# Another order of the head, and the first sequence's reciprocals as a bit guess and two squares on three engines

### What is the reference?

```python
h = (hidden - mu) * rsqrt(var + LN_EPS) * ln_g + ln_b
query, keys, values = lin(h, Wq, bq), lin(h, Wk, bk), lin(h, Wv, bv)
qw = exp(lin(query, Wqa, bqa) * scale)
qw = qw / cumsum(qw, axis=1)
pooled_query = cumsum(qw * query, axis=1)
mixed_keys = pooled_query * keys
kw = exp(lin(mixed_keys, Wka, bka) * scale)
kw = kw / cumsum(kw, axis=1)
pooled_keys = cumsum(kw * mixed_keys, axis=1)
return pooled_keys * values
# around it:
x = x + ga * attention(layernorm(x) * (1 + ca) + sa)
h = layernorm(x) * (1 + cb) + sb
x = x + gb * feed_forward(h)      # 25 tiles of 128 hidden rows
```

### What does the change do?

For the first sequence `sum_and_invert` (a running sum, then VectorE's reciprocal) is replaced. The sum now goes to PSUM. ScalarE reads its bits as an integer and writes the negated ones plus an offset as bits of a first guess of 1/sum; VectorE multiplies guess and sum (`test`); ScalarE makes two squares of linear terms of that product; VectorE multiplies the weighed values, which GpSimd made from the guess, by the two quadratics.

The order changes too. The projections' order becomes q, k, v, qa, ka, and v's weights are rounded earlier. In HEAD, ka0 and ka1 stand next to each other, and v1 comes behind them. The modulation's shift, scale and gate products (`sb`, `cb`, `gb`) move from behind x1 to behind the second sequence's z1, into another bank. `split_q` goes between VectorE's second layer-norm statistics. The first sequence's mixed values are no longer added to x ahead of the transposes: TensorE transposes x early, adds the transposed mixed values in the same bank, and GpSimd adds them to `xT` later.

```diff
-PROJ = {"q": 0, "k": 1, "qa": 2, "v": 3, "ka": 4}
+PROJ = {"q": 0, "k": 1, "v": 2, "qa": 3, "ka": 4}
-HEAD += [(1, n) for n in ("z0", "z1", "k0", "k1")] + [(0, n) for n in ("v0", "v1", "ka0", "ka1")]
+HEAD += [(1, n) for n in ("z0", "z1", "k0", "k1")] + [(0, n) for n in ("v0", "ka0", "ka1", "v1")]
...
@@ GpSimd @@
             def mix_first_values(c):
-                v, x = qkv[0][:, 0, 0, c], xT[:, 0, c]
-                mark(pool.tensor_tensor(v, v, qkv[0][:, 1, 0, c], ALU.mult))
-                settle()
-                pool.tensor_tensor(x, x, v, ALU.add).then_inc(x1_first, 1)
+                v = qkv[0][:, 0, 0, c]
+                pool.tensor_tensor(v, v, qkv[0][:, 1, 0, c], ALU.mult).then_inc(mixed_first, 1)
+            def add_mixed(k):
+                pool.tensor_tensor(xT[:, k, cols(0)], xT[:, k, cols(0)], qkv[0][:, 0, k, :],
+                                   ALU.add).then_inc(x1_first, 1)
-            def weigh(nth, x, m, c=slice(0, S)):
+            def weigh(nth, x, m):
                 pool.wait_ge((qprod, kprod)[x], m + 1)
-                pool.wait_ge(inverted, nth)
+                pool.wait_ge(tested, nth)
...
-            for m in range(KD):
-                query_product(0, m)
+            query_product(0, 0)
             weigh(1, 0, 0)
+            query_product(0, 1)
+            weigh(2, 0, 1)
             for k in range(KD):
                 split_z(k)
-            weigh(2, 0, 1)
             mix_first_keys()
             split_mixed()
             weight_low(0, 0)
-            for m in range(KD):
-                key_product(0, m)
-            weight_low(1, 1)
+            key_product(0, 0)
             weigh(3, 1, 0)
+            key_product(0, 1)
+            weigh(4, 1, 1)
             for m in range(KD):
                 split_q(1, m)
-            for c in HALF:
-                weigh(4, 1, 1, c)
             pool.wait_ge(pooled, 3)
...
@@ TensorE @@
+                elif kind == "x" and b == 0:
+                    if m == 0:
+                        pe.wait_ge(xT_in, 16)
...
+                    pe.wait_ge(mixed_first, m + 1)
+                    pe.wait_ge(mixed_second, m + 1)
...
             for g in HEAD[:-1]:
                 group(*g)
-                if g == (0, "x1"):
-                    modulation(["sb", "cb", "gb"], wmod_in, bank[0])
+                if g == (1, "z1"):
+                    pe.wait_ge(group_out, OUT[0, "q1"])
+                    modulation(["sb", "cb", "gb"], wmod_in, bank[1])
...
@@ ScalarE @@
+            def guess(nth, m):
+                act.wait_ge(summed, nth)
+                act.activation(run[:, m, :].bitcast(mybir.dt.int32), sum_ps(m)[:].bitcast(mybir.dt.int32), ACT.Copy,
+                               scale=-1.0, bias=FLIP).then_inc(guessed, 1)
+            def squares(nth, m, to):
+                act.wait_ge(tested, nth)
+                if nth == KD:
+                    act.wait_ge(scaled_once, 1)
+                for n, out in enumerate((to, sum_ps(m))):
+                    ins = act.activation(out[:], sum_ps(m)[:], ACT.Square, scale=ROOT, bias=quad_bias[:, n:n + 1])
+                ins.then_inc(squared, 1)
...
             out_of(0, "qa0")
-            proj_high(PROJ["ka"])
-            normalize(1, range(NT))
+            normalize(1, range(0, 2))
             out_of(0, "qa1")
+            guess(1, 0)
+            normalize(1, range(2, 3))
+            guess(2, 1)
+            for m in range(KD):
+                squares(m + 1, m, bank[0])
+            normalize(1, range(3, 4))
             out_of(0, "k0")
             for k in range(KD):
                 out_of(1, f"z{k}")
-            for s in range(LEAD - 1):
-                weight_high(s, s)
+            weight_high(0, 0)
+            take_modulation()
             for k in range(KD):
                 out_of(1, f"k{k}")
-            weight_high(LEAD - 1, LEAD - 1)
             for m in range(KD):
                 mixed_high(0, m)
...
                 out_of(*g)
+                if g == (0, "ka1"):
+                    for m in range(KD):
+                        guess(KD + m + 1, m)
+                    for m in range(KD):
+                        squares(KD + m + 1, m, bank[2 + m])
+                    weight_high(1, 1)
...
@@ VectorE @@
-            def sum_and_invert(m, weights):
-                idle = group_bank(0, f"{weights}{m}")
+            def sum_up(m, weights):
                 dve.wait_ge(group_out, OUT[0, f"{weights}{m}"])
-                total = mark(dve.tensor_tensor_scan(run[:, m, :], ew[:, m, :], idle[:], 0.0, ALU.add, ALU.bypass))
-                settle(total)
-                dve.reciprocal(run[:, m, :], run[:, m, :]).then_inc(inverted, 1)
+                dve.tensor_tensor_scan(sum_ps(m)[:], ew[:, m, :], sum_ps(m)[:], 0.0,
+                                       ALU.add, ALU.bypass).then_inc(summed, 1)
+            def test(nth, m):
+                dve.wait_ge(summed, nth)
+                dve.wait_ge(guessed, nth)
+                dve.tensor_tensor(sum_ps(m)[:], run[:, m, :], sum_ps(m)[:], ALU.mult).then_inc(tested, 1)
+            def scale_weighed(nth, m, squares):
+                dve.wait_ge(squared, nth)
+                dve.wait_ge(weighed, nth)
+                dve.scalar_tensor_tensor(out=run[:, m, :], in0=squares[:], scalar=(ROOT * QUADRATICS[0][1]) ** 2,
+                                         in1=run[:, m, :], op0=ALU.add, op1=ALU.mult).then_inc(scaled_once, 1)
+                dve.wait_ge(scaled_once, nth)
+                dve.scalar_tensor_tensor(out=run[:, m, :], in0=sum_ps(m)[:], scalar=(ROOT * QUADRATICS[1][1]) ** 2,
+                                         in1=run[:, m, :], op0=ALU.add, op1=ALU.mult).then_inc(inverted, 1)
...
             for m in range(KD):
-                sum_and_invert(m, "qa")
+                sum_up(m, "qa")
             for m in range(KD):
-                pool_weighed(m + 1, m, "qa", 0)
+                test(m + 1, m)
+            for m in range(KD):
+                scale_weighed(m + 1, m, bank[0])
+                pool_weighed(m + 1, m + 1, m, 0)
```

More of the change, by code:

```diff
@@ L42 @@
 LN_EPS = 1e-5
+FLIP = 2.0 ** 31
+LEAD_TERM = 0.0007243295904538804
+QUADRATICS = ((2.93667777, 4.03499107), (7.68832223, 2.49376163))
+ROOT = LEAD_TERM ** 0.25
 QK_SCALE = 1.0 / D ** 0.5
@@ L107, in adaln_block @@
         ident = sb("ident", [P, P])
+        quad_bias = sb("quad_bias", [P, len(QUADRATICS)])
         neg_half = sb("neg_half", [P, NT])
@@ L163, in adaln_block @@
         ga_taken, bvga_ready, pooled, x1_first = (sem(n) for n in ("ga_taken", "bvga_ready", "pooled", "x1_first"))
+        mixed_first, mixed_second = sem("mixed_first"), sem("mixed_second")
         gb_ready, mixed_values = sem("gb_ready"), sem("mixed_values")
@@ L177, in adaln_block @@
         inverted, weighed = sem("inverted"), sem("weighed")
+        summed, guessed, tested, squared, scaled_once = (
+            sem(n) for n in ("summed", "guessed", "tested", "squared", "scaled_once"))
         shifted, exp_ready, comb_ready = sem("shifted"), sem("exp_ready"), sem("comb_ready")
@@ L219, in adaln_block, with sum_ps @@
         chosen = side_ps[:, D:D + NT * E].rearrange("p (t e) -> p t e", t=NT)
+        def sum_ps(m):
+            return bank[HEAD_BANK[0, "qa"] + m]
         def h_ps(t):
@@ L282, in _ @@
             pool.memset(neg_half[:], -0.5)
+            for n, (real, _) in enumerate(QUADRATICS):
+                mark(pool.memset(quad_bias[:, n:n + 1], -ROOT * real))
             pool.memset(prob[:, :, E:E + 1], -1.0)
@@ L347, in split_mixed @@
                 pool.tensor_tensor(mxl[:, 0, :], qkv[0][:, 1, 0, :], mxh[:, 0, :], ALU.subtract).then_inc(mk_split[0], 1)
-            def weigh(nth, x, m, c=slice(0, S)):
+            def weigh(nth, x, m):
                 pool.wait_ge((qprod, kprod)[x], m + 1)
-                pool.wait_ge(inverted, nth)
-                pool.tensor_tensor(run[:, m, c], run[:, m, c], qkv[0][:, x, m, c], ALU.mult).then_inc(weighed, 1)
+                pool.wait_ge(tested, nth)
+                pool.tensor_tensor(run[:, m, :], run[:, m, :], qkv[0][:, x, m, :], ALU.mult).then_inc(weighed, 1)
             def split_z(k):
@@ L368, in _ @@
             inverse_std(0, 2, of_batch[1])
-            proj_low(PROJ["qa"])
+            for name in ("v", "qa", "ka"):
+                proj_low(PROJ[name])
             inverse_std(1, 2, of_batch[1])
-            for name in ("v", "ka"):
-                proj_low(PROJ[name])
             pool.wait_ge(ga_taken, 1)
@@ L403, in _ @@
                 query_product(1, m)
-            weight_low(2, 2)
+            for s in range(1, 3):
+                weight_low(s, s)
+            pool.wait_ge(group_done, NTH[0, "x1"])
+            pool.wait_ge(mixed_second, KD)
+            for k in range(KD):
+                add_mixed(k)
             for s in range(STEPS):
@@ L493, in _ @@
                         (1, "k0"): (group_out, OUT[1, "z0"]), (1, "k1"): (group_out, OUT[1, "z1"]),
```

(80 more changed lines are left out.)

### Where does the old version spend its time?

The page is one execution under the profiler, slowest core; times in us unless marked ns, Lnnn a source line. Parts: engine busy times, 40 slices in busy tenths (PEclk is TensorE's granted clock), DMA queues, the critical chain, the costliest instruction groups (busy, mean ns, idle before and its releaser), DMA issues.

```text
span 291.7 us, 3767 instructions
## 1 busy us (share of the span) xinstructions
PE 268.9 (92%) x1180; PEld 217.8 (75%) x1180; DVE 197.1 (68%) x335; ACT 145.0 (50%) x234; POOL 138.7 (48%) x106
## 2 busy tenths in 40 slices
PE   3888799599998699999999999999999999999994
PEld 2866486498786587888787888878888888888883
DVE  2998939843879998899766677455454454545542
ACT  4568457233533268843553838554445544454420
POOL 1468859770550645657544345434543455434500
PEclk9979789859999799999999999999999999999999
DMA  7950002001147263473555234345555446545101
GB/s 229 394 226 0 2 11 98 1 12 44 54 117 195 90 170 101 137 222 93 181 161 178 103 110 137 112 158 190 175 180 162 142 149 177 176 146 183 53 2 72
DMA packets 18352, 37.52 MB, mean 129 GB/s; under 512 B 2944, under 2 KB 4736, under 8 KB 18208
## 3 DMA queue, kind: packets, MB, share of 16 engines
q1 hardware_dynamic: 17424, 35.95, 39.5%
q10 hardware_dynamic: 912, 1.38, 1.4%
HBM read 36.20 MB, written 1.11 MB: 128 GB/s over the span
## 4 chain that ended last, share of the span: by engine, by line
PE 63%; DVE 17%; POOL 7%; ACT 4%; issue 4%; DMA 3%; SPq 0%; DVEq 0%; ACTq 0%; POOLq 0%
PE bank L433 20%; PE bank L434 19%; PE bank L442 19%; DVE run L1008 2%; PE bank L470 2%; DMA cwide<-crows 1%; DMA xtok<-in_x 1%; DVE act_l L1155 1%; DVE bank L1143 1%; POOL run L353 1%; DVE bank L1148 1%; DVE run L962 1%; POOL rstd L294 1%; DVE xT L1165 1%; ACT ew L734 1%
## 5 line engine op out<-in xcount | busy, mean ns | idle before, releaser
L304 POOL TENSOR_TENSOR wl<-stage,wh 128x768 fp32r<-128x768 f32 x50 | 95.6, 1911 | 115.6 <-ACT wh L668 115.6
L433 PE MATMUL bank<-hh,wh 128*128 128x512 f32 x200 | 80.2, 401 | 3.6 <-POOL wl L304 2.7
L434 PE MATMUL bank<-hh,wl 128*128 128x512 f32 x200 | 78.8, 394 | 0.0
L782 ACT ACTIVATE act_h<-bank 128x512 fp32r<-128x512 f32 x50 | 30.0, 599 | 83.6 <-DVE bank L1148 77.0
L442 PE MATMUL bank<-hl,wh 128*128 128x512 f32 x196 | 60.8, 392 | 0.0
L1143 DVE TENSOR_TENSOR bank<-bank,cwide 128x512 f32<-128x512 f32 x44 | 30.7, 697 | 33.7 <-PE bank L442 32.1
L1155 DVE TENSOR_TENSOR act_l<-bank,act_h 128x512 fp32r<-128x512 f32 x50 | 34.2, 683 | 24.0 <-ACT act_h L782 23.9
L433 PEld LDWEIGHTS bank<-hh,wh 128*128 128x128 f32 x200 | 38.3, 191 | 13.3 <-POOL wl L304 3.7
L434 PEld LDWEIGHTS bank<-hh,wl 128*128 128x128 f32 x200 | 38.3, 191 | 7.5
L442 PEld LDWEIGHTS bank<-hl,wh 128*128 128x128 f32 x196 | 37.1, 189 | 7.9
L668 ACT ACTIVATE wh<-stage 128x768 fp32r<-128x768 f32 x50 | 42.1, 841 | 0.0
(11 more groups left out here) (149 smaller groups left out, 296.8 us busy)
## 6 DMA issues: line engine op xcount, KB each, us to landing
stage<-in_tiles SPq DMA_DIRECT2D x50, 384.0 KB, 3.3
cwide<-crows SPq DMA_DIRECT2D x40, 128.0 KB, 3.5
cwide<-crows SPq DMA_DIRECT2D x8, 224.0 KB, 3.4
cwide<-crows SPq DMA_DIRECT2D x8, 192.0 KB, 3.6
qkv<-in_aw SPq DMA_DIRECT2D x5, 256.0 KB, 5.5
cwide<-crows SPq DMA_DIRECT2D x8, 160.0 KB, 3.5
xT<-in_xT SPq DMA_DIRECT2D x1, 1024.0 KB, 10.7
outT<-xT ACTq DMA_DIRECT2D x4, 256.0 KB, 2.8
```

What stands on the lines that cost most here:

```text
L304: pool.tensor_tensor(wl[:, r % RING, :], stage[:, r % STAGE, 0:WCOLS], wh[:, r % RING, 0:WCOLS], ALU.subtract).then_inc(wl_ready, 1)
L433: pe.matmul(out, wts_h[k], x_h[k], start=first and k == 0, stop=False)
L434: pe.matmul(out, wts_l[k], x_h[k], start=False, stop=False)
L782: act.activation(act_h[:, r % 3, :], u_ps[r % len(u_ps)][:], ACT.Copy).then_inc(acth_ready, 1)
```

### How fast was the old version?

| quantity | before |
| --- | --- |
| median time | 291.68 us |
| time of the profiled execution | 293.65 us |
| its span | 291.7 us |
| PE busy | 268.9 us (92%) |
| DVE busy | 197.1 us (68%) |
| ACT busy | 145.0 us (50%) |
| POOL busy | 138.7 us (48%) |
| mean granted TensorE clock | 0.959 |
| reciprocals of 128x512 (L1008) | 4, together 13.4 us |

### What did the forecast say?

The prediction took TensorE to bound the kernel from about 64 us and a chain over four engines to pace the head; +4.5 - 2.3 - 0.5 = +1.7 us gave 293.4 us, range 288.8 to 296.5.

### What happened to the run time?

Slower: a run takes 4.0% more time than it did.

The changed kernel takes 304.39 us (median of 4 runs, 303.89 to 304.73) against 292.27 us of the kernel before in the same comparison: a ratio of 1.0398, 95% interval 1.0358 to 1.0438. It is 12.1 us slower, and outside the range that was forecast. The profiled execution took 304.73 us, with a span of 302.9 us.

The account below looks back on a forecast made before the run.

Parts of the forecast that it names:

- The part after 64 us is bound by TensorE and untouched: Whole kernel from about 64 us on: TensorE bounds it, and the change leaves that part alone.
- From the first query sum to the second pooled query 1 to 1.5 us are saved: Head, first round of reciprocals: the replacement saves only some 1 to 1.5 us, which does not reach the mixed keys.
- The first key weights come 4.5 us later, at most 5: Head, up to the first key weights: late second-batch keys delay ScalarE's rounding of mixed keys; 4.5 us later (2 to 5).
- The late transposes: Head, second batch: its last normalization stands behind guesses and squares on ScalarE, so transposes come about 4 us later.
- 4.91 us of modulation: Head, TensorE: the modulation's 24 matmuls, 4.91 us, stand ahead of the second batch's keys.
- the half clock: Head, TensorE: the moved modulation runs at the half clock that followed the idle stretch before.
- 2.3 us are won behind x1: Between x1 and the first normalized tile: modulation gone; its 4.91 us covered over 3 us anyway, so about 2.3 us won.
- 0.5 us is left from the second round: Second reciprocals, shorter by 2 to 3 us: GpSimd mixes only after splitting late second-batch queries, leaving 0.5 us.
- The strongest way to the faster side: TensorE's clock is full before the moved modulation ends: it costs 2.9 us, second round keeps 2.5 us, kernel takes 289 us.

### Why the time went up, and where the prediction failed

The main cause is the new order of the lists. In the head every engine works through a fixed list, and the second batch's pieces are filler between those of the first sequence. The new lists put this filler behind the reciprocals' steps on ScalarE (last normalization, z, q) and the modulation ahead of the second batch's keys on TensorE, while TensorE's list still has the filler's matmuls ahead of what the first sequence needs. So the first sequence waits for filler that was itself held back by the first sequence's own steps.

The changed kernel itself shows it best. With the new reciprocals kept and three places of its lists altered (the modulation back behind x1, the second batch's z taken out ahead of the first squares, and its q ahead of the second squares) it took 297.61 us, a ratio of 1.0148 to the kernel before, where the change had 1.0398: 2.5 of the 4.0% are order. With VectorE's old reciprocals put back and only the new order left, the kernel was still 3.6% slower than before by its ratio (302.79 us; the kernel before had a median of 293.81 us beside it), though there TensorE waited for GpSimd's splits, 3.49 and 3.15 us, and not for ScalarE. With the new reciprocals alone, in the old order, it was 1.75% slower (297.09 us; 293.30 us beside it). The two parts alone make more than both together, so they are not independent. The 1.5% that the three alterations leave is about what the new reciprocals cost in the old order, but that it is their share is not shown.

The Trainium skill says on the page "PSUM — Partial Sum Buffer", section "Engine vs sequencer instructions", that the queues of ScalarE, VectorE and GpSimd are strict first-in-first-out and that matmuls start and complete in program order. The trace agrees: in the changed kernel TensorE was idle for 4.59 us and for 4.23 us, each time for one piece in ScalarE's list.

The forecast was a sum of +4.5, -2.3 and -0.5 us; measured were +6.8 us up to the first key weights (the start of ScalarE's exp for them), +5.1 us from there until x1 was ready (VectorE's last statistics of it), and -1.3 us from there to the router's logits. Point by point:

- *The part after 64 us is bound by TensorE and untouched.* Right to within 1.4 us: just ahead of the router's logits 0.8 us was lost (the last section says how), and from them to the end the difference grows only from 10.6 to 11.2 us.
- *From the first query sum to the second pooled query 1 to 1.5 us are saved, and they do not reach the mixed keys.* The second holds, the first was too large: the sum starts at 25.33 us (25.08 before) and the second pooled query ends at 36.75 us (36.83 before), so only 0.3 us was saved. The mixed keys were then rounded at 46.16 us, 9 us later than that.
- *The first key weights come 4.5 us later, at most 5.* The mechanism was right, the size too small: 6.8 us. The late transposes, 4.91 us of modulation and the half clock were all in the forecast. The term that was too small is that of the transposes: they ended 6.2 us later (35.44 us, 29.24 before) and not 4. The two key groups behind the modulation took 5.2 us, mostly at 1.2 GHz. With the modulation alone put back behind x1 the key weights came 5.2 us earlier, and the kernel took 300.88 us.
- *2.3 us are won behind x1, as the modulation is gone from there.* The size was near: from x1 to ScalarE's first high part of the normalized tile it took 3.8 us and not 5.9 us, so 2.1 us came, of which 0.8 us was lost again before the logits (the last section says how). But the move is not what brought them: with the modulation put back behind x1, the same stretch took 3.7 us. The modulation had been dear there (5.12 us) since TensorE had idled and run at 1.2 GHz; behind a busy TensorE it took 2.74 us and was all but hidden by statistics and normalization.
- *0.5 us is left from the second round, since GpSimd's mixing sets x1.* This is the step that failed most, with the wrong sign: key weights to x1 took 20.7 us, where the kernel before took 15.6. GpSimd was done at 62.54 us, but x1 came at 69.64 us. The forecast followed GpSimd and ScalarE and did not go down TensorE's list. There four groups of the second batch stand before x, and TensorE began them only after 4.23 us of idling, since ScalarE took out q0 late; behind them come the transposes of xT, 1.8 us that nothing hides. With q0 and q1 taken out ahead of the squares, and nothing else altered, the stretch shrank to 18.5 us, as the stall moved one group on; the time, 303.17 us, hardly moved.
- *The strongest way to the faster side: the clock returns early.* It did not: the granted clock was 0.50 from 32 to 44 us, through the modulation and most of the keys.

What stays open: how the 4.3 us that remain after the three alterations (297.61 us against 293.30) divide between GpSimd's order, TensorE's x behind the second batch's query weights, and the reciprocals. In that kernel's trace TensorE still waits 2.86 us for GpSimd's split of z and 3.39 us for ScalarE's v0, but no kernel changed GpSimd's list alone or moved x forward.

### What carries over to other kernels?

When a long instruction on one engine is replaced by short ones on three, look first at what stands behind the new instructions in each engine's list, and follow those pieces through all lists until one meets the critical chain again; the sum of busy times says nothing about it. Filler work is harmless only while it is in time: whatever delays it delays all that comes after it in TensorE's list. And do not price a moved block by its duration in the old place: the modulation's 24 matmuls cost 5.1 us after an idle stretch and 2.7 us behind a busy one.

### What did the runs show of the hardware?

One thing was not expected: in the changed kernel, and in all five kernels that were made from it and keep most of its order, VectorE's two subtractions for the first feed-forward tile's low parts took 3.7 to 3.8 us instead of 1.29 us. The timeline of the kernel after, VectorE and GpSimd, each instruction by itself:

```profile
74.26 1.82 POOL L318 TENSOR_TENSOR wl<-stage,wh 128x768 fp32r<-128x768 f32 x1
...
75.20 1.43 DVE L960 TENSOR_TENSOR hl<-hf,hh 128x512 fp32r<-128x512 f32 x1
...
76.04 2.27 POOL L318 TENSOR_TENSOR wl<-stage,wh 128x768 fp32r<-128x768 f32 x1
...
76.56 2.30 DVE L960 TENSOR_TENSOR hl<-hf,hh 128x512 fp32r<-128x512 f32 x1
```

GpSimd subtracts two weight tiles in the same 4 us. Alone, one subtraction of VectorE lasts 0.68 us, and one of GpSimd 1.85 us (at 48.10 us in this kernel). Here VectorE's first ends 0.55 us after GpSimd's first (76.63 and 76.08 us), GpSimd's second takes 2.27 us, and VectorE's second ends 0.55 us after that (78.86 and 78.31 us): it looks as if each had waited for the other's instruction to end. The Trainium skill says on the page "SBUF — State Buffer", section "SBUF: two separate sides", that VectorE with two SBUF inputs and a GpSimd instruction that reads SBUF share a port pair as an exclusive lock, held for the whole instruction. The trace agrees. TensorE waited 0.7 us for the second subtraction, and the stretch from the first feed-forward high part to the logits grew from 6.2 to 7.0 us (63.67 to 69.87, and 73.45 to 80.48). In the kernel before, GpSimd had finished its tile at 64.15 us, ahead of VectorE's subtractions at 65.43 us.
